# Second expert stage and last expert stage of an eight-core fused kernel: broadcast rows in four reads, both tiles per product

### What is the reference?

```
# expert layer 1 (the kernel's F1): 8 experts, 2 chosen, hidden width 256
rw, sel = top_k(xf @ router_w.T + experts_bias, 2);  rw = softmax(rw)
cw = (one_hot(sel) * rw[..., None]).sum(1)
moe_out = einsum('td,teh,ehd->td', cw, silu(xf @ w1) * (xf @ w3), w2)
# expert layer 3 (F3): 4 experts, 2 chosen, hidden width 256
g = softmax(layer_norm(h) @ router_w.T);  top2_w, top2_idx = top_k(g, 2)
top2_w = top2_w / (sum(top2_w) + 1e-8)
hid = relu(layer_norm(einsum('bsd,edh->bseh', h, w1), ln_g, ln_b))
expert_out = einsum('bseh,ehd->bsed', hid, w2)
out = layer_norm(sum(expert_out[top2_idx] * top2_w), on_g, on_b)
```

### What does the change do?

The row reads of F1 are four per group (256 KB each) and were two (512 KB each), and the sync engine waits for the last row read of F1, group 0, before it issues the bulk loads (the F2 experts and the last up and down weights). In F3, group 1, the up products and the bias products take both tiles at once (256 columns), both deviations are turned between up products, and the units alternate between the tiles: (0,0), (1,0), (0,1), (1,1), (0,2), (0,3), (1,2), (1,3) as tile, expert. The routing of F3 is the same arithmetic cut into more steps, with the division by the deviation done beside other steps, and the output statistics are cut into steps; the order strings follow.

```
--- before.py
+++ after.py
@@ -40,13 +40,13 @@
 ROUTED = {p: CHUNKS[p] - SHARED[p] for p in CHUNKS}
 SPREADS = {F0: 16, F1: 8, F2: 8}
 PRODS = 14
-SPREAD_PIECES = {F0: 4, F1: 2}
+SPREAD_PIECES = {F0: 4, F1: 4}
 YCS, YSS = 4, 4
 BATCHES = (0, 1), (1, 3), (3, 5), (5, 7), (7, 8)
 HID3 = 256
 E3 = EXPERTS[F3]
 Q3 = E3 * HID3 // P
-UNITS3 = [[(range(TG), e) for e in range(E3)], [((i,), e) for i in range(TG) for e in range(E3)]]
+UNITS3 = [[(range(TG), e) for e in range(E3)], [((i,), e) for i, e in ((0, 0), (1, 0), (0, 1), (1, 1), (0, 2), (0, 3), (1, 2), (1, 3))]]
 N3 = tuple(len(u) for u in UNITS3)
 TURNS3 = (1, TG)
 ROUTER_AT = {F0: slice(0, 32), F1: slice(32, 40), F2: slice(40, 48), F3: slice(48, 52)}
@@ -75,7 +75,7 @@
 prepare A3.0 upF2.1 A3.0 prepare A3.0 frontF2.1 prepare frontF2.1 upF2.1*2 downF2.1 upF2.1 A3.0 frontF2.1 A3.0*2
 upF2.1 frontF2.1 A3.0 upF2.1 A3.0*2 downF2.1 frontF2.1 A3.0*2 upF2.1 A3.0 downF2.1 A3.0 upF2.1 A3.0 downF2.1 upF2.1
 F3.0 downF2.1*4 F3.0 downF2.1 F3.0*3 A3.1*3 F3.0*5 A3.1 F3.0*2 A3.1*2 F3.0 A3.1*3 F3.0 A3.1*4 F3.0 A3.1 F3.0*2 F3.1*4
-upF3.1*2 F3.1 upF3.1*9 downF3.1*4 upF3.1 downF3.1*4
+upF3.1 F3.1 upF3.1*7 downF3.1*8
 """
 
 SCALAR_ORDER = """
@@ -108,9 +108,10 @@
 prepare gateF2.0*3 A2.1 gateF2.0 A2.1 gateF2.0*2 A2.1*2 gateF2.0*3 A2.1 gateF2.0*3 A2.1*2 gateF2.0*3 A2.1 normF2.1*3
 gateF2.0 normA3.0 normF2.1 normA3.0*3 frontF2.1 prepare frontF2.1*2 prepare gateF2.1 A3.0 gateF2.1 A3.0*2 gateF2.1*3
 A3.0 gateF2.1*2 A3.0*2 gateF2.1*3 A3.0*2 gateF2.1*2 A3.0 gateF2.1 normF3.0 gateF2.1 A3.0 gateF2.1 normF3.0*2
-gateF2.1*2 F3.0 normF3.0 gateF2.1 normF3.0 gateF2.1 normA3.1*3 F3.0 normA3.1 F3.0 routeF3.0 F3.0 A3.1 F3.0 A3.1 F3.0
-A3.1*2 F3.0 routeF3.0 A3.1*2 mixF3.0 A3.1*2 mixF3.0 A3.1 normF3.1 A3.1 normF3.1 mixF3.0 normF3.1*3 mixF3.0 outF3.0
-F3.1*2 routeF3.1 outF3.0 routeF3.1 outF3.0 mixF3.1*4 outF3.1 outF3.0 mixF3.1*2 outF3.1 mixF3.1*2 outF3.1*2
+gateF2.1*2 F3.0 normF3.0 gateF2.1 normF3.0 gateF2.1 normA3.1*3 F3.0 normA3.1 F3.0 routeF3.0*4 F3.0 A3.1 F3.0 A3.1 F3.0
+A3.1*2 F3.0 routeF3.0*8 A3.1*2 mixF3.0 A3.1*2 mixF3.0 A3.1 normF3.1 A3.1 normF3.1 mixF3.0 normF3.1*3 mixF3.0 outF3.0*3
+F3.1*2 routeF3.1*4 outF3.0 routeF3.1*2 outF3.0 routeF3.1 outF3.0 routeF3.1*2 outF3.0 routeF3.1*3 mixF3.1*2 outF3.0
+mixF3.1*4 outF3.1 mixF3.1 outF3.1*2 mixF3.1 outF3.1*5
 """
 
 POOL_ORDER = """
@@ -288,7 +289,7 @@
     K.qkT_psum = signal("qkT_psum", {A3: 2})
     K.qkT_ready = signal("qkT_ready", {A3: 2})
 
-    K.gu_psum = signal("gu_psum", CHUNKS | {F3: (2 * N3[0], N3[1])})
+    K.gu_psum = signal("gu_psum", CHUNKS | {F3: (2 * N3[0], E3)})
     K.th_ready = signal("th_ready", CHUNKS)
     K.gate_made = signal("gate_made", CHUNKS)
     K.prod_made = signal("prod_made", CHUNKS)
@@ -582,6 +583,7 @@
     spread_weights(nc, sp, K, F0, 1)
     spread_weights(nc, sp, K, F1, 0)
     sp.wait_ge(K.down_done.sem, K.down_done.ended(F0, 1))
+    sp.wait_ge(K.c_loaded[F1][0][-1], 16)
     load_experts(F2)
     load(K.w1, "experts_up_3", K.experts_loaded[F3])
     load(K.w2, "experts_down_3", K.experts_loaded[F3])
...
@@ -2203,40 +2172,35 @@
             pe.wait_ge(K.mix_steps.sem, K.mix_steps.ended(p, 0))
         nc.tensor.transpose(K.bank[STD3[i]][:, P:2 * P], K.std[:, i, :], K.ident[:, :]).then_inc(K.stdT_psum.sem, 1)
 
-    def biases_added(i):
+    def biases_added(experts):
         pe.wait_ge(K.bT_ready, 1)
-        pe.wait_ge(K.stdT_ready.sem, K.stdT_ready.value(p, g, i + 1))
-        if i:
-            pe.wait_ge(K.hid_ready.sem, K.hid_ready.value(p, g, E3))
+        pe.wait_ge(K.stdT_ready.sem, K.stdT_ready.ended(p, g))
         for c in range(2):
-            at = c * GC + i * P
-            for e in range(E3):
+            for e in experts:
                 row = slice(e * P // E3, e * P // E3 + 1)
-                last = nc.tensor.matmul(K.bank[Z3[e]][:, at:at + P], V.bT[row, c * P:(c + 1) * P],
-                                        V.stdT[row, i * P:(i + 1) * P], start=False, stop=True, skip_group_check=True)
+                last = nc.tensor.matmul(K.bank[Z3[e]][:, c * GC:(c + 1) * GC], V.bT[row, c * P:(c + 1) * P],
+                                        V.stdT[row, 0:GC], start=False, stop=True, skip_group_check=True)
                 if c:
                     last.then_inc(K.gu_psum.sem, 1)
 
-    for i in range(TG):
-        for e in range(E3):
+    for e in range(E3):
+        yield
+        if e == 0:
+            pe.wait_ge(L.yT_ready.sem, L.yT_ready.value(p, g, 1))
+            pe.wait_ge(K.w1g_made, 2)
+            pe.wait_ge(K.hid_ready.sem, K.hid_ready.ended(p, 0))
+        elif e == 2:
+            pe.wait_ge(K.ysT3_ready.sem, K.ysT3_ready.ended(p, 0))
+        pe.wait_ge(L.yT_ready.sem, L.yT_ready.value(p, g, 2))
+        for c in range(2):
+            nc.tensor.matmul(K.bank[Z3[e]][:, c * GC:(c + 1) * GC], K.w1g[:, e, c * P:(c + 1) * P], yT[:, 0:GC],
+                             start=c == 0, stop=False, skip_group_check=True)
+        if e in (1, 2):
             yield
-            pe.wait_ge(L.yT_ready.sem, L.yT_ready.value(p, g, i + 1))
-            if i == 0 and e == 0:
-                pe.wait_ge(K.w1g_made, 2)
-                pe.wait_ge(K.hid_ready.sem, K.hid_ready.ended(p, 0))
-            elif i == 0 and e == 2:
-                pe.wait_ge(K.ysT3_ready.sem, K.ysT3_ready.ended(p, 0))
-            elif i == 0 and e == 3:
-                pe.wait_ge(L.yT_ready.sem, L.yT_ready.value(p, g, 2))
-            for c in range(2):
-                at = c * GC + i * P
-                nc.tensor.matmul(K.bank[Z3[e]][:, at:at + P], K.w1g[:, e, c * P:(c + 1) * P], yT[:, i * P:(i + 1) * P],
-                                 start=i == 0 and c == 0, stop=False, skip_group_check=True)
-    for i in range(TG):
-        yield
-        deviations_turned(i)
-        yield
-        biases_added(i)
+            deviations_turned(e - 1)
+    for experts in ((0, 1), (2, 3)):
+        yield
+        biases_added(experts)
 
 
 def last_downs_tensor(nc, pe, K):
@@ -2252,7 +2216,7 @@
             pe.wait_ge(K.var_steps.sem, K.var_steps.ended(p, g))
         for c in range(2):
             last = nc.tensor.matmul(K.bank[DOWN3[n % len(DOWN3)]][:, 0:D], V.hid[g][n % E3][:, c * P:(c + 1) * P],
-                                    K.w2[:, 2 * (n % E3) + c, :], start=c == 0, stop=c == 1)
+                                    K.w2[:, 2 * UNITS3[g][n][1] + c, :], start=c == 0, stop=c == 1)
         last.then_inc(K.down_done.sem, 1)
 
     for n in range(N3[g]):
@@ -2299,15 +2263,14 @@
         yield
         act.wait_ge(K.stdT_psum.sem, K.stdT_psum.value(p, g, i + 1))
         act.activation(V.stdT[:, i * P:(i + 1) * P], K.bank[STD3[i]][:, P:2 * P], ACT.Copy).then_inc(K.stdT_ready.sem, 1)
-        for e in range(E3):
-            n = i * E3 + e
-            yield
-            act.wait_ge(K.gu_psum.sem, K.gu_psum.value(p, g, n + 1))
-            if n >= E3:
-                act.wait_ge(K.down_done.sem, K.down_done.value(p, g, n - E3 + 1))
-            act.activation(V.hid[g][e].rearrange("p (c q) -> p c q", c=2),
-                           K.bank[Z3[e]].rearrange("p (c t) -> p c t", c=2)[:, :, i * P:(i + 1) * P], ACT.Relu)\
-                .then_inc(K.hid_ready.sem, 1)
+    for n, ((i,), e) in enumerate(UNITS3[g]):
+        yield
+        act.wait_ge(K.gu_psum.sem, K.gu_psum.value(p, g, e + 1))
+        if n >= E3:
+            act.wait_ge(K.down_done.sem, K.down_done.value(p, g, n - E3 + 1))
+        act.activation(V.hid[g][n % E3].rearrange("p (c q) -> p c q", c=2),
+                       K.bank[Z3[e]].rearrange("p (c t) -> p c t", c=2)[:, :, i * P:(i + 1) * P], ACT.Relu)\
+            .then_inc(K.hid_ready.sem, 1)
 
 
 def l3_experts_prepare(nc, dve, K):
@@ -2387,11 +2350,70 @@
 
 
 def last_route_vector(nc, dve, K, g):
-    steps = Steps(K.route_steps, F3, g)
-    yield
-    route_first(nc, dve, K, F3, g, steps, K.bank[LOGITS3[g]])
-    yield
-    route_second(nc, dve, K, F3, g, steps, 0)
+    p = F3
+    steps = Steps(K.route_steps, p, g)
+    R, V, L = route_views(K, p), K.v[p], K.ln[p]
+    E, k = R.E, TOP[p]
+    four = slice(0, E3)
+    yield
+    dve.wait_ge(K.logits_psum.sem, K.logits_psum.value(p, g, 1))
+    dve.wait_ge(L.steps.sem, L.steps.ended(p, g))
+    lg = K.bank[LOGITS3[g]][:, 0:TG * E3].rearrange("p (t e) -> p t e", t=TG)
+    dve.tensor_tensor(R.tmp[:, :, four], lg, V.second[:, g, :].unsqueeze(2).to_broadcast([P, TG, E3]), ALU.mult)\
+        .then_inc(steps.sem, steps.one())
+    yield
+    dve.wait_ge(steps.sem, steps.value())
+    dve.tensor_tensor(R.score[:, :, four], R.tmp[:, :, four], K.logit_bias3[:, :].unsqueeze(1).to_broadcast([P, TG, E3]),
+                      ALU.add).then_inc(steps.sem, steps.one())
+    yield
+    dve.wait_ge(steps.sem, steps.value())
+    dve.tensor_reduce(R.sum, R.score, axis=AX.X, op=ALU.max).then_inc(steps.sem, steps.one())
+    yield
+    dve.wait_ge(steps.sem, steps.value())
```

(51 more changed lines are left out.)

### What does the profiler show before the change?

How to read it: one execution, slowest core, us unless ns; L and a number is a source line. 1 busy time by engine, 2 the same in 40 slices (tenths; PEclk the granted TensorE clock), 3 DMA queues, 4 the chain that set the end, 5 groups by cost and what they waited for, 6 DMA issues and landing times.

```text
span 261.5 us, 5634 instructions; the slowest of 8 cores (257.5 to 261.5 us)
## 1 busy us (share of the span) xinstructions
PE 243.6 (93%) x2032; PEld 196.7 (75%) x2032; DVE 194.7 (74%) x684; ACT 106.5 (41%) x246; POOL 106.7 (41%) x163
## 2 busy tenths in 40 slices
PE   7799999999999999999999999999999998897883
PEld 7446676899759998678987888888975786476672
DVE  7784689978889578975797897856667679655875
ACT  2266843613136323444213443244515651465031
POOL 2436404864208845067420754580026614601511
PEclk9799999999999999999999999999999999679999
DMA  7895001998049000396006000000000000000001
GB/s 148 260 338 200 4 0 46 224 295 309 1 110 214 7 0 1 60 293 245 0 2 149 14 3 0 1 3 3 3 0 1 1 3 0 0 3 0 5 10 30
DMA packets 6091, 19.51 MB, mean 75 GB/s; under 512 B 1600, under 2 KB 2544, under 8 KB 5680
## 3 DMA queue, kind: packets, MB, share of 16 engines
q1 hardware_dynamic: 6064, 19.16, 26.1%
HBM read 18.81 MB, written 0.34 MB: 73 GB/s over the span
## 4 chain that ended last, share of the span: by engine, by line
PE 74%; DVE 8%; DMA 6%; ACT 5%; issue 4%; POOL 1%; POOLq 0%; DVEq 0%; SPq 0%; ACTq 0%
PE ps L1725 14%; PE ps L1699 13%; PE ps L1700 11%; DMA work<-c_scratch 5%; PE ps L927 3%; PE ps L750 3%; PE ps L918 2%; PE ps L910 2%; PE ps L2131 2%; PE ps L2233 1%; PE ps L2141 1%; PE ps L817 1%; PE ps L1389 1%; PE ps L1100 1%; DMA c_scratch<-cw_rows 1%
## 5 line engine op out<-in xcount | busy, mean ns | idle before, releaser
L1808 POOL TENSOR_TENSOR work<-work 128x256 f32<-128x256 f32 x64 | 45.4, 727 | 50.9 <-DMA work<-c_scratch 27.7
L1772 ACT ACTIVATE work<-ps 128x256 f32<-128x256 f32 x88 | 33.1, 383 | 61.5 <-PE ps L1700 61.3
L1821 DVE SCALAR_TENSOR_TENSOR work<-work,ps 128x256 f32<-128x256 f32 x88 | 36.6, 416 | 18.4 <-ACT work L1772 18.1
L1725 PE MATMUL ps<-raw,work 128*128 128x128 f32 x352 | 47.7, 277 | 1.0 <-POOL work L1808 1.0
L1725 PEld LDWEIGHTS ps<-raw,work 128*128 128x128 f32 x352 | 44.8, 192 | 3.5 <-POOL work L1808 1.8
L1699 PE MATMUL ps<-yT_expert,raw 128*128 128x256 f32 x144 | 45.0, 394 | 0.8 <-ACT vd L1341 0.6
L1700 PE MATMUL ps<-yT_expert,raw 128*128 128x256 f32 x144 | 42.8, 379 | 0.0
L1828 DVE SCALAR_TENSOR_TENSOR work<-work,ps 128x256 f32<-128x256 f32 x88 | 36.7, 417 | 1.8
L1700 PEld LDWEIGHTS ps<-yT_expert,raw 128*128 128x128 f32 x144 | 27.4, 190 | 3.7
L1699 PEld LDWEIGHTS ps<-yT_expert,raw 128*128 128x128 f32 x144 | 22.9, 190 | 7.8 <-DVE work L1828 4.5
L682 POOL TENSOR_TENSOR raw<-raw,minus_half 128x2 f32<-128x2 f32 (+3 forms) x11 | 8.8, 803 | 32.6 <-DVE raw L714 20.8
(11 more groups left out here) (281 smaller groups left out, 448.6 us busy)
## 6 DMA issues: line engine op xcount, KB each, us to landing
work<-c_scratch SPq DMA_DIRECT2D x16, 256.0 KB, 7.0
raw<-in_experts SPq DMA_DIRECT2D x3, 1152.0 KB, 14.7
raw<-in_experts SPq DMA_DIRECT2D x4, 768.0 KB, 10.8
work<-c_scratch SPq DMA_DIRECT2D x4, 512.0 KB, 6.6
raw<-in_experts SPq DMA_DIRECT2D x2, 960.0 KB, 14.0
w_x<-in_w_x SPq DMA_DIRECT2D x1, 896.0 KB, 17.2
w_c<-in_w_c SPq DMA_DIRECT2D x1, 576.0 KB, 7.0
raw<-in_experts_up SPq DMA_DIRECT2D x1, 512.0 KB, 13.0
```

Of the source, the lines that this page charges most:

```text
L1725: last = nc.tensor.matmul(d_bank[:, i * P:(i + 1) * P], prod[:, i * P:(i + 1) * P], weight(K, p, j, 2), start=False, stop=j == J - 1 and i ...
L1772: act.activation(V.th[n % 3], K.bank[up_bank(p, g, j)][:, 0:GC], ACT.Tanh, scale=0.5).then_inc(K.th_ready.sem, 1)
L1808: pool.tensor_tensor(prod, prod, V.c[:, r, :], ALU.mult).then_inc(K.hid_made.sem, 1)
L1821: dve.scalar_tensor_tensor(out=V.gate[n % 2], in0=V.th[n % 3], scalar=1.0, in1=bank[:, 0:GC], op0=ALU.add, op1=ALU.mult).then_inc(K.gate_m ...
```

### What were the times without the change?

| what | before |
|---|---|
| time, median of 3 runs | 261.82 us (261.5 to 262.01) |
| profiled execution: its own time | 263.26 us |
| profiled execution: span of the slowest core (core 3) | 261.5 us |
| spans of the eight cores | 258.1, 258.1, 258.5, 261.5, 259.1, 259.6, 257.5, 257.6 us |
| their mean granted TensorE clock | 1.0, 1.0, 0.993, 0.98, 0.993, 0.993, 1.0, 1.0 |
| TensorE busy | 243.6 us (93%) |
| VectorE busy | 194.7 us (74%) |
| ScalarE busy | 106.5 us (41%) |
| GpSimd busy | 106.7 us (41%) |
| broadcast reads, 4 of 512 KB (F1) | median 6.6 us from issue to landing |
| broadcast reads, 16 of 256 KB (F0) | median 7.0 us from issue to landing |
| first reader of the bulk-loaded last weights (VectorE, line 2317) | at 137.44 us |

### Did it help?

Change in run time: -0.46%.

| what | before | changed |
|---|---|---|
| time, median | 262.07 us (18 runs of 261.5 to 263.12 us, and one of 298.15 us) | 261.39 us (19 runs, 260.25 to 261.76) |
| ratio of the runs | | 0.9954, 95% interval 0.9938 to 0.997 |
| profiled execution: its own time | 263.26 us | 260.91 us |
| span of its slowest core | 261.5 us (core 3) | 259.1 us (core 7) |
| TensorE busy on that core | 243.6 us | 241.4 us |

The account below looks back on a forecast made before the run. The prediction took the matrix engine, busy 93% of the span, to bound the kernel; 0.7 us from the late rows and 1.3 us from the tail gave 261.8 - 2.0 = 259.8 us, range 257.8 to 261.6.

Parts of the forecast that it names:

- The late rows: Second expert stage, groups 0 and 1: earlier first pieces remove TensorE's waits of 0.28 + 0.70 us, about 1.0, counted as 0.7.
- Holding the bulk loads back costs nothing: Second expert stage: bulk loads issued a few microseconds later cost nothing, as their first reader comes at 137.44.
- The tail: After the up products end at 250.23: the last statistics start near 256.4 instead of 257.68, counted as 1.3 us.
- TensorE's half of it: Tail: both bias products end near 251.8, and eight downs at 2.05 us per four run without a gap to about 255.9.
- The slowest core and its clock: Core 3, clock 0.98, 261.5 us, over 3 us behind full-clock cores: the dip may vanish or move, widening the range both ways.
- The way to end slower: Shifted stages idle TensorE where a core's clock falls longer than core 3's: 3 us lost against 2.0 gained, 262.8 us.

### Why was the prediction right in direction and too large?

The main cause of the measured 1.2 us (ratio 0.9954, 0.9938 to 0.997) is two parts of about equal size. The last stage is 0.55 us shorter, from 14.93 to 14.38 us between the form products and the last write of X, on every core; run alone, that part gave a ratio of 0.9981. And the second expert stage makes TensorE stand less often for late broadcast rows on the cores where they come late; run alone, that part gave 0.9974, about 0.7 us. Their sum is 1.2 us. Each ratio by itself is near the noise (0.9952 to 1.001 and 0.9947 to 1.0001). The cores show the two parts apart: the last stage's part alone took the median of the fastest core from 257.6 to 257.05 us, and the second expert stage's part alone left the fastest core at 257.5 us and took the slowest from 261.1 to 260.2 us.

**Sum and range.** Forecast was 2.0 us less, 259.8 us; measured was 261.39, inside the range of 257.8 to 261.6, and 1.2 us less by the ratio. The direction was right, the size was not.

**The late rows (counted 0.7 us): right in size, in part by luck.** The forecast took the waits of 0.28 and 0.70 us of the slowest core for the price. With this part alone the ratio was 0.9974, about 0.7 us, with an interval from 0 to 1.4 us. There were four such waits on three of the eight cores before and none after, and the distance from the end of F0 to the end of F1's group 0 was 33.0 to 33.8 us, differing by core, and became 33.0 to 33.1 on all. But one profile is a thin base for a price: with the same reads and bulk loads another kernel's trace had six late cores, with waits up to 1.35 us, and with four reads and the loads held back one core in another trace still waited 0.43 us. The matmuls' waits also understate the loss: the wait of 0.28 us went with 0.54 us more between those two ends. And one statement in this step missed: that four reads bring the first rows over 1 us earlier in both groups. In group 0 the median of the eight cores went from 6.35 to 5.1 us; in group 1, where no bulk load ran beside the reads, from 4.6 to 4.25 us. Even these 0.3 us aren't clear of the spread, as the five kernels with four reads have medians of 4.0 to 4.9 us there. What does differ in group 1 is the late core: with two reads matmuls waited on 3 of 24 cores, with four on none of 40.

The Trainium skill, DMA: Bandwidth & Descriptors, section Anatomy of one DMA, puts the time of a DMA issued from GpSimd at a fixed part of about 2.0 us plus bytes by rate. These reads are issued by the sync engine, but the trace agrees in kind: with half the bytes in the first read, 4.25 of 4.6 us were still there in group 1.

**Holding the bulk loads back costs nothing: right.** With the new last stage, two reads and the bulk loads held back the kernel took 261.37 us, with four reads and the loads not held back 261.34 us, with both 261.39 us.

**The tail (counted 1.3 us): the term that was mis-sized; it measured 0.55 us.** TensorE's half of it held: downs without a gap were forecast to end 11.67 us after the form products' start (255.9 - 244.23), and they ended at 11.48 us, 1.45 us sooner than before. The step that failed is "The last statistics then start near 256.4, [...] only the first tile's output stands in between". Two things stood in between. With alternating units the first tile's statistics come among the last mixes, and the last mix started 0.53 us after the last down's end, where it had been 0.1 us; that those rows hold it back is read from VectorE's order, and no run moved them. Then the first tile's output waits 0.28 us for GpSimd and works 0.35 us ahead of the second tile's statistics. With these statistics moved ahead of that output they started 0.51 us sooner, and the kernel took 260.55 us, a ratio of 0.9917. So 0.9 of TensorE's 1.45 us was given back on VectorE, which the forecast had treated as following TensorE: it had the output in between, and put it at nothing.

**The slowest core and its clock: the caution was right.** The forecast widened the range because core 3 had a granted clock of 0.98. In the changed kernel's profile core 3 is at 0.997 and core 7 at 0.982. (The 0.995 of its undisturbed cores, 1.0 before, costs nothing: on core 4 the clock was 1.00 to 254 us and 0.51 behind it, where TensorE had ended its work at 251.6 us.) The level moved to another core rather than away: over the changed kernel's runs the fastest core took 256.9 us and the slowest 259.6 us (medians).

**The way to end slower**, a longer fall of some core's clock, did not come about: the lowest mean clock of a core in the changed kernel's 19 runs was 0.982, and core 3 had 0.98 before.

### What carries over to other kernels?

When the producer on the critical path gets faster, follow the consumer's order string to its end: here VectorE's stream, worked in the order it is written, took back 0.9 of 1.45 us. Of this, 0.5 us was one cheap operation that waits for a third engine and was placed ahead of the critical one. An operation that must wait for another engine belongs behind everything that doesn't depend on it. A wait seen on one core of eight can be worth more in the time of the slowest core than its mean over the cores, so read it on all cores, and in the weight loads as well as the matmuls. Two ways of keeping bulk loads from delaying a small transfer that something waits for were enough here to keep the first group's matmuls from waiting, each alone: to cut the transfer into pieces, or to hold back the loads that nothing needs yet.

### What did the runs show of the hardware that was not expected?

- The tail is the same to 0.01 us on all eight cores of a profile (13.44 or 13.45 us before, 12.90 or 12.91 us after), while the cores' spans differ by up to 4 us. The differences between cores arise earlier, in waits for DMA and in the granted clock.
- The same broadcast read, with the same code ahead of it, took from 4.9 to 7.7 us to its first product on the eight cores of one execution.
- TensorE's clock fell in the stretch of F3's beginning, behind rows where TensorE had been idle part of the time. In the changed kernel, core 7 (stretch and its length in us, TensorE busy with count, granted clock, DMA share, GB/s):

```profile
220.00:224.00 4.00, 3.05 (x11) 0.80 0.01 2
224.00:228.00 4.00, 3.40 (x12) 0.50 0.00 0
228.00:232.00 4.00, 4.00 (x38) 0.85 0.02 4
```

  The same of core 4 of that execution, and its last stretch:

```profile
220.00:224.00 4.00, 3.01 (x16) 1.00 0.01 2
...
254.00:256.90 2.90, 0.00 (x0) 0.51 0.15 43
```

  0.50 is the lower of the two levels, 1.2 GHz, the other being 2.4 GHz. The core reached the form products at 242.32 us, core 4 of the same execution, at full clock there, at 240.11 us. Core 4's TensorE had been busy 3.01 of the 4.00 us from 220.00 to 224.00, hardly less than core 7's 3.05, at a clock of 1.00, so the busy share of that stretch doesn't tell which core's clock will fall. The Trainium skill, TensorE: Matmul & The Clock Gate, Part 1, says that "the default state is throttled, and activity releases the throttle"; this trace agrees at the kernel's end: on core 4, where TensorE ended its work at 251.6 us, the granted clock from 254 us on was 0.51. Which core it hits changed from execution to execution, and no kernel here took it away.
- Sixteen one-row bias products of 256 columns took 1.16 us where two sets of sixteen with 128 columns had taken 2 x 0.73 us.
